# Query stacks loaded row by row in four transfers, a row of B issued earlier, and a clearing on POOL moved into the loop

## What was changed

Each query stack of 64 rows was one transfer with the source broadcast over a leading dimension of 2 (`[2, 32, 512]`); it is now two transfers of 32 rows, so there are four query transfers and one key transfer a unit, and the semaphore's target is 80 a stack in place of 48. The third row of B (`b_row(2)`) is issued after the last parts go out and ahead of the waits for them, in place of after the stacks of units three and four. POOL clears the buffers of units three and four after the first accumulation and the scan input of the third half pass, in place of ahead of the loop.

```diff
                 for j in range(2):
-                    sp.dma_start(QSR[v % 4][64 * j:64 * j + 64, j].bitcast(F32),
-                                 parts[0][b, n, j].rearrange("d w u t -> (d w) (u t)").unsqueeze(0).broadcast_to(
-                                     [2, 2 * HD, 2 * S])).then_inc(ev("stack%d" % (v % 2)), 16)
+                    for r in range(2):
+                        row = 64 * j + 32 * r
+                        sp.dma_start(QSR[v % 4][row:row + 32, j].bitcast(F32),
+                                     parts[0][b, n, j].rearrange("d w u t -> (d w) (u t)")
+                                     ).then_inc(ev("stack%d" % (v % 2)), 16)
...
             parts_out(2)
             parts_out(3)
+            b_row(2)
             sp.wait_ge(ev("parts0"), 16 * 12)
...
             for s in range(0, 2 * NS, 2):
-                if s // 2 + 2 < NS:
+                if 2 < s // 2 + 2 < NS:
                     b_row(s // 2 + 2)
...
-            pool.wait_ge(ev("parts0"), 16 * 12)
-            pool.wait_ge(ev("parts1"), 16 * 12)
-            own(pool.memset(QSR[2][64:, 0].bitcast(F32), 0.0))
-            own(pool.memset(QSR[3][64:, 0].bitcast(F32), 0.0))
-            own(pool.memset(QSR[2][0:64, 1].bitcast(F32), 0.0))
-            pool.memset(QSR[3][0:64, 1].bitcast(F32), 0.0).then_inc(ev("zero"), 1)
             for m in range(2 * NS):
                 sum_states(m)
                 if m + 2 < 2 * NS:
                     scan_inputs(m + 2)
+                if m == 0:
+                    pool.wait_ge(ev("dbu"), 3)
+                    pool.wait_ge(ev("parts0"), 16 * 12)
+                    pool.wait_ge(ev("parts1"), 16 * 12)
+                    own(pool.memset(QSR[2][64:, 0].bitcast(F32), 0.0))
+                    own(pool.memset(QSR[3][64:, 0].bitcast(F32), 0.0))
+                    own(pool.memset(QSR[2][0:64, 1].bitcast(F32), 0.0))
+                    pool.memset(QSR[3][0:64, 1].bitcast(F32), 0.0).then_inc(ev("zero"), 1)
...
-                    pe.wait_ge(ev("stack%d" % (v % 2)), 48 * (v // 2 + 1))
+                    pe.wait_ge(ev("stack%d" % (v % 2)), 80 * (v // 2 + 1))
```

## The computation

```python
# attention, layer 0 (x is (4, 256, 256); every projection is a ternary "bitlinear")
attn = jnp.einsum('bhsd,bhtd->bhst', q, k) / np.sqrt(D)
attn = jnp.where(causal[None, None], attn, NEG_INF)
attn = jax.nn.softmax(attn, axis=-1)
out = jnp.einsum('bhst,bhtd->bhsd', attn, v)

# selective scan, layer 0
def step(state, inp):
    d, b, c, u = inp
    dA = jnp.exp(d[..., None] * A)
    state = state * dA + (d * u)[..., None] * b[:, None, :]
    y = jnp.einsum('bdn,bn->bd', state, c)
    return (state, y)
```

## Baseline

| | us |
|---|---|
| median of 3 runs | 494.17 (493.99 to 494.81) |
| the profiled execution, its time | 491.35 |
| its span, slowest core | 489.6 (cores 483.3 to 489.6) |
| PE busy | 355.0 (73%) |
| DVE busy | 326.8 (67%) |
| POOL busy | 224.2 (46%) |
| share of the chain that ended last: DMA `KST<-k_parts` | 21% |
| POOL L530, 32 times | 75.4, 2357 ns each |
| POOL L520, 32 times | 75.2, 2351 ns each |

### Profiler output for the unedited kernel

The page is one execution under the profiler, slowest core; times in us unless marked ns, Lnnn a source line. Parts: engine busy times, 40 slices in busy tenths (PEclk is TensorE's granted clock), DMA queues, the critical chain, the costliest instruction groups (busy, mean ns, idle before and its releaser), DMA issues.

```text
span 489.6 us, 5709 instructions; the slowest of 8 cores (483.3 to 489.6 us)
## 1 busy us (share of the span) xinstructions
PE 355.0 (73%) x1946; PEld 234.6 (48%) x1959; DVE 326.8 (67%) x632; ACT 221.0 (45%) x468; POOL 224.2 (46%) x165
## 2 busy tenths in 40 slices
PE   4997325566576475666668749588968898799997
PEld 2443112344344344344435414347745877686675
DVE  2989964587758485867777687998997423553422
ACT  2649521245344243424354413989954533572321
POOL 7553874698848577685858790004730000000000
PEclk9789755588878787977788968899999879999999
DMA  7703451422222132322220040030045914000000
GB/s 210 239 7 130 155 180 62 153 93 79 83 73 64 51 87 82 86 86 87 86 81 6 2 171 0 14 160 0 1 192 188 331 64 173 0 2 0 1 0 11
DMA packets 15311, 42.75 MB, mean 87 GB/s; under 512 B 1545, under 2 KB 6674, under 8 KB 14002
## 3 DMA queue, kind: packets, MB, share of 16 engines
q1 hardware_dynamic: 15282, 42.39, 26.6%
HBM read 37.99 MB, written 4.39 MB: 87 GB/s over the span
## 4 chain that ended last, share of the span: by engine, by line
PE 40%; DMA 23%; DVE 16%; SPq 7%; ACT 6%; POOL 4%; issue 3%; POOLq 0%; ACTq 0%; DVEq 0%
PE bank L1321 32%; DMA KST<-k_parts 21%; PE decays L1321 5%; SPq L355 3%; SPq L332 2%; DVE rm L1164 2%; DMA k_parts<-QK 1%; POOL QK L505 1%; DVE stats L927 1%; DVE XN L953 1%; DVE XN L1139 1%; SPq L328 1%; ACT PRT L689 1%; ACT PROD L755 1%; PE decays L1681 1%
## 5 line engine op out<-in xcount | busy, mean ns | idle before, releaser
L530 POOL TENSOR_TENSOR Y<-Y,PROD 128x1024 f32<-128x1024 f32 x32 | 75.4, 2357 | 47.4 <-DVE PROD L1067 47.4
L1059 DVE TENSOR_TENSOR_SCAN DA<-decays,scan_mem 128x1024 f32<-128x1024 f32 x32 | 73.1, 2283 | 24.6 <-issue 14.0
L1321 PE MATMUL bank<-KST,QST 128*128 128x128 f32 (+1 forms) x128 | 34.1, 386 | 62.4 <-DMA KST<-k_parts 54.8
L520 POOL TENSOR_TENSOR scan_mem<-DTU,QTC 128x1024 f32<-128x1024 f32 x32 | 75.2, 2351 | 6.7 <-DMA QTC<-rows_b 5.5
L1321 PEld LDWEIGHTS bank<-KST,QST 128*128 128x128 f32 x128 | 26.5, 257 | 69.8 <-DMA KST<-k_parts 57.1
L669 ACT ACTIVATE decays<-UD,A 128x510 f32<-128x510 f32 x64 | 41.3, 678 | 37.2 <-DVE DA L1059 31.3
L1048 DVE TENSOR_REDUCE MX<-bank 128x2 f32<-128x512 f32 x32 | 22.0, 689 | 36.2 <-PE bank L1321 36.1
L1321 PE MATMUL bank<-PRT,ATTN 128*17 128x256 f32 (+1 forms) x256 | 29.5, 353 | 19.0 <-ACT PRT L691 17.7
L1067 DVE TENSOR_TENSOR PROD<-DA,bank 128x1024 f32<-128x1024 f32 x32 | 39.1, 1222 | 3.3 <-issue 0.5
L681 ACT ACTIVATE MR<-bank 24x256 bf16<-24x256 f32 x24 | 9.0, 374 | 55.3 <-PE bank L1321 55.3
L1321 PE MATMUL bank<-QST,KST 128*128 128x512 f32 x64 | 32.8, 513 | 0.0
(11 more groups left out here) (352 smaller groups left out, 869.0 us busy)
## 6 DMA issues: line engine op xcount, KB each, us to landing
QTC<-rows_b SPq DMA_DIRECT2D x16, 512.0 KB, 9.0
QST<-q_parts SPq DMA_DIRECT2D x32, 128.0 KB
KST<-k_parts SPq DMA_DIRECT2D x16, 256.0 KB
WEA<-we_dram SPq DMA_DIRECT2D x4, 768.0 KB, 9.7
QK<-wkv_dram SPq DMA_DIRECT2D x1, 2048.0 KB, 7.7
WQ<-wq_dram SPq DMA_DIRECT2D x1, 2048.0 KB, 8.8
UD<-wo_dram SPq DMA_DIRECT2D x1, 2048.0 KB, 8.3
X<-x_dram SPq DMA_DIRECT2D x1, 1024.0 KB, 7.4
```

What stands on the lines that cost most here:

```text
L520: pool.tensor_tensor(DBU[:, half].rearrange("p (k n) -> p k n", k=KD), DTU[:, :, cs], BROW[:, i % 2, cs].unsqueeze(1).broadcast_to([P, KD, ...
L530: pool.tensor_tensor(ys, ys, PROD[:, m % 2].rearrange("p (k b) l -> p k (b l)", k=KD), ALU.add).then_inc(ev("y_acc"), 1)
L1059: dve.tensor_tensor_scan(ST.rearrange("p g l -> p (g l)"), decays[:], DBU[:, m % 2], 0.0, ALU.mult, ALU.add).then_inc(ev("scan"), 1)
L1321: return pe.matmul(o, l, r, start=start, stop=stop)
```

## Measured

Faster: a run takes 9.8% less time than it did.

The changed kernel takes 445.21 us (median of 4 runs, 443.02 to 449.18) and the kernel before 494.08 us in the same comparison (4 runs, 493.39 to 494.81): a ratio of 0.902, 95% interval 0.8935 to 0.9105. The forecast was 462 us with a range of 454 to 474, so the gain is 48.9 us where 32 were forecast.

A forecast was written before the change was run, and what follows sets the result against it. The prediction took the middle stage to be bound by the stack loads, then by POOL and DVE. From 494.2 us it took 32, 30 for twelve units and 2 for the later clearing, giving 462 us, range 454 to 474.

The forecast's parts named there:

- The loop was bound by the landing of the stacks: Middle stage: the matmul engine waits for a stack load in each unit of two head pairs, 13.3 us a unit.
- the tail: End of each unit's stack load, 148 to 151 us: query transfers on two engines each; 3.5 to 4 us would go.
- The added issue: Two more transfers a unit lengthen the issue from 1.03 to about 2.1 us, which comes off the gain.
- the loop of load and release: Middle stage, each unit: loading and releasing stacks comes to about 10.3 us, 13.3 less 4 plus 1.
- POOL and DVE then bound the unit at 10.3 us: Middle stage after the change: POOL's two 2.35 us operations make 5.15 us a half pass, 10.3 us a unit.
- Twelve units save about 3 us each: Middle stage: twelve units at about 3 us each give 34 to 36 us, taken as 30 us.
- the allowance for PE: Middle stage: PE, busy 8.5 us a unit at a lowered clock, may hold some units; 34 to 36 becomes 30 us.
- The later clearing gives 2 us at the start: Start of the loop: first accumulation goes ahead of the wait for the parts, an estimated 2 us more.
- the early row nothing: Third row of B, issued early: costs nothing.
- The strongest way to slower: Middle stage: tail is the key stack's own and stays, 1.07 us added issue in twelve units: 507 us; slower 0.03.

## Looking back

### Why the gain was forecast on the right mechanism and a third too small

The main cause of the measured gain, 48.9 us of 494.1: each query transfer of the kernel before had a copy dimension of 2 outermost, so it ran on two of the 16 DMA engines, and PE waited for its landing in each of twelve units of the loop, 42.0 us in all. With the two dimensions exchanged and nothing else, still two transfers a unit, the kernel took 458.97 us on a chip where the kernel before took 503.08 and the kernel with four transfers of 32 rows 458.73. The loop, from its first to its last scan, took a median of 158.8 us over the cores with the dimensions exchanged; on the same chip it took 207.6 us where the copy dimension stayed outermost. The Trainium skill, page "DMA: Bandwidth & Descriptors", section "Rules for kernel authors", says the same: an outermost dimension of size c below 16, "e.g. a leading zero-stride broadcast of c copies", keeps the whole transfer to at most c engines. The trace agrees: behind the bursts of the kernel before the mean share of the 16 engines stayed at 0.13 to 0.16 while PE stood idle, at about 50 GB/s, and two of 16 are 0.125.

- **The loop was bound by the landing of the stacks, and the tail was the query transfers' although the chain named the key stack.** Right. Before, the matmuls were released about 8.3 us after the issue of the key stack, and it lands in 2.9 us after, though its own transfer did not change.
- **The added issue, about 1.07 us a unit, comes off the gain.** Nothing of it did. The queue is longer by 0.66 us (1.69 in place of 1.03 us), but the loop of load and release, estimated at 10.3 us with the added issue in it, is not what the new loop waits for: from 80 to 225 us no wait of PE is put down to a transfer any more.
- **POOL and DVE then bound the unit at 10.3 us.** Right in what bounds, too long in the size. From 100 to 220 us DVE is busy 111.2 of 120 us and POOL 114.2. But the 5.15 us a half pass were POOL's two operations of 2.35 us, 4.7 us, divided by its busy share in a loop that still waited. From the fourth to the 29th scan the changed kernel takes 4.87 us a half pass, 9.7 us a unit.
- **Twelve units save about 3 us each, and PE, which may hold some, takes back about 5 us: 30 us.** This is the step that failed, and the largest part of the miss: from the third to the last scan 39.8 us were gained. The count of twelve was right, the worth of each was not. Before, PE waited for a stack twelve times in the loop, 42.0 us in all or 3.5 us each, and the 25 half passes from the fourth to the 29th scan became shorter by the same 42.0 us; the last three gave 2.2 us back. The forecast had 3 us for each, since it set the new unit 0.6 us too long, and then 2.5 us with the allowance for PE. PE holds nothing: it is busy for about 3.6 us a half pass, after 4.1 (90.97 us in 25 half passes from 100 to 220 us, after 91.16 us in 22 from 100 to 240 us), as its granted clock over these stretches rose from 0.80 to 0.92. Nor does it hold at a lower clock: with the two dimensions exchanged, on a core where the clock was 0.83 from 100 to 220 us, the first to the last scan took 159.1 us, beside 160.1 us on the changed kernel's slowest core. Before, the clock had been at 0.50 of full speed, the 1.2 GHz level, at 162 us, after PE had stood idle for a load since 159 us, and the first two matmuls of the next unit took 0.80 us, where those of the unit before took 0.50 us.
- **The later clearing gives 2 us at the start, the early row nothing.** Size and cause were both off. First to third scan went from 19.68 to 13.19 us, 6.5 us. With the clearing and the early row alone the start was as early, but the fourth scan came 16.2 us after the third in place of 9.3, and the kernel took 505.19 us beside 503.08 for the kernel before. With the four transfers alone the start was 13.20 us too, and it was kept. The reason shows in the trace ahead of the loop: the query stacks of units one and two sat in the same queue ahead of the last parts, whose issue ended at 74.45 us before and at 67.11 us after. POOL waited 8.20 us for those parts, up to 79.85 us, and the third scan waited for POOL. The four transfers alone bring those issues forward (69.39 us, with the first scan at 66.83 us, close to the 67.07 us of the kernel before), and so do the exchanged dimensions alone: they ended at 67.71 us with the first scan at 66.09 us, POOL waited 0.65 us, and the third scan came 13.19 us after the first. So the transfers on two engines held the issues back; by what way they did so in the queue is not shown.
- **The strongest way to slower, the tail being the key stack's own, for 507 us.** Excluded by the exchanged dimensions: the key transfers were untouched there, and the tail went.

The sum again with the measured terms, on the slowest core: 39.8 us from the third scan on and 6.5 us ahead of it, where 30 and 2 stood. The other 2 us of that core's 48.3 us of span lie ahead of the first scan, whose start varies as much between cores.

On one chip the whole change took 445.81 us and the four transfers alone 445.37 us. So the moved clearing and the early row carry no part of the gain. The early row does spare POOL a wait, 3.94 us with the row put back, but at a point where the loop waits for the matmuls anyway: the fourth scan came 9.3 us after the third with the row early and late.

### What to carry to other kernels

Where DMA bandwidth falls to a low, level share behind a burst and only then a wait ends, divide the share by 1/16: a share of 0.13 came from transfers on two engines here. Then look for a transfer with so small an outermost dimension, even if another on the same semaphore is named. Put the rows outermost and the copy inside, or make one transfer of each copy; here both gave the same time, and the added issues cost nothing. When such a wait is removed from a loop, take its worth from the waits themselves (42.0 us in twelve here). Take the new pace from the length of the operations on the engine that bounds the loop then, not from its busy share while it still waited, and make no allowance for an engine whose busy time stays far under that pace.

### What the runs showed of the hardware

- Bytes and number of rows being equal, the order of two dimensions of a transfer of 128 KB, 32 times in a kernel, was worth 44 us of 503 us. With the 32 rows outermost it lands in a median of 2.7 us.
- The transfers on two engines slowed others of the same queue: the row of B, 512 KB, landed in a median of 9.0 us before and of 4.7 us with nothing but the two dimensions of the query transfers exchanged.
- The granted clock of a stage can differ between the cores of one execution: with the four transfers alone it was 0.79 on core 0 and 0.98 on core 2 from 360 to 440 us, and the stage behind the loop took 231.5 and 215.5 us. The loop did not take longer on core 0 for it (first to last scan 158.1 us, and 163.5 us on core 2; clock from 100 to 220 us 0.84 and 0.88).
